# A graph layer on one core: silu and its input one step earlier, gathers split around the message subtraction, one minimum gone

## The chip, the cores and the metric

The kernel runs on one core of one Trainium2 chip. The metric is the device time of one execution in microseconds (us). The engines of the core run side by side, each through its own queue in order: TensorE (PE in the profile; PEld is its weight load), VectorE (DVE), ScalarE (ACT), GpSimd (POOL) and SyncE (SP), which issues most DMAs. They wait for one another with semaphores.

## The reference

One message passing layer over 50,000 nodes of 256 features and 75,000 edges, a GRU step, a layer norm, and a second layer norm over the residual:

```python
row, col = (edge_index[0], edge_index[1])
h = jnp.concatenate([x[row], x[col]], axis=-1)
msgs = jax.nn.silu(h @ W1.T + b1) @ W2.T + b2
agg = jax.ops.segment_sum(msgs, row, num_segments=n_nodes)
cnt = jax.ops.segment_sum(jnp.ones((row.shape[0], 1), x.dtype), row, num_segments=n_nodes)
agg = agg / (cnt + 1e-08)
gi = agg @ w_ih.T + b_ih
gh = x @ w_hh.T + b_hh
r = jax.nn.sigmoid(i_r + h_r)
z = jax.nn.sigmoid(i_z + h_z)
n = jnp.tanh(i_n + r * h_n)
x_new = (1.0 - z) * n + z * x
# layer norm of x_new with gamma and beta, then
x = _layernorm(x + layer)
```

`i_r, i_z, i_n` are the thirds of `gi`, and `h_r, h_z, h_n` those of `gh`. Inputs and outputs are float32.

## The kernel before

Stage 1 (to about 930 us of the profiled execution) prepares weights, sorts the edges into a table by their source node's tile, and computes both halves of the first product for all nodes: `xa_rows` (source half, as a high and a low part) and `xb_rows` (destination half) in HBM.

Stage 2 is a loop over NT = 391 tiles of 128 nodes. For each tile the edges lie in FAST = 2 rounds of up to 128 edges. What happens to tile c, by the names of the stages (the helper functions inside the last block):

- GpSimd: `fetch_slot` (L1260) copies the edge slots of GROUP = 3 tiles at once, so in every third step. `gather` (L1268) issues one indirect DMA for each round, which brings the destination rows of `xb_rows` into `got`.
- VectorE: `select` (L1115) builds the one-hot matrices `sel16`. ScalarE widens them (`widen_sel`, L1049). TensorE transposes `xs` and `sel16` (`transposes`), ScalarE and VectorE copy that out as a high and a low part (`x_high` L1020, `x_low` L1099, `copy_sel_t` L1055).
- TensorE `spread_sources` (L959, L960) brings each edge's source half into the bank `b_pre`, and signals `pre_done`. VectorE `add_destinations` (L1107) adds `got` and writes `pre` (`pre_ready`). ScalarE `silu` runs the activation twice, into `msg_h` (L1027) and `msg` (L1030). GpSimd `message_low` (L1281) writes the rest, `msg_l = msg - msg_h`.
- TensorE `sum_messages` (L970, L971) adds the messages of the tile's nodes into the bank `b_sum`: 256 sums, and two columns that both hold the number of edges. It waits for `sel_ready` and `msg_l_done`.
- VectorE `number` (L1161, L1162) writes the minimum of the two count columns and one into `mean`, and the count + 1e-8 into `inv`. `inverse` (L1166) takes its reciprocal. ScalarE `scale_sum` (L1066) writes the sums times that into the first 256 columns of `mean`.
- TensorE `transpose_mean` (L979) transposes `mean` in three blocks. The third holds the two columns of the counts and two of ones: with them the biases enter the gates (W2 is folded into the weights `wc`). ScalarE `mean_high` (L1014) and VectorE `mean_low` (L1093) copy this out as `mh` and `ml`.
- TensorE `hidden_gates` and `hidden_candidate` multiply x by `whh`, `input_gates` (L985, L987 and L930) multiplies the mean by `wc`; all products are three split ones (L930). `input_gates` waits for `ml_done` and signals `rz_done` and, at its end, `n_done`.
- ScalarE `gates` (L1037); VectorE `reset_gate` (L1123, waits for `trz_done` and `n_done`) and `candidate_input` (L1130); ScalarE `candidate` (L1061); GpSimd `differ` (L1275); VectorE `gated_difference` (L1136, writes `zd`) and `new_state` (L1142, writes `xn`).
- The norms: VectorE `state_stats` (L1147), `state_moments` (L1154), `norm_gamma` (L1177), `add_beta` (L1184), `residual` (L1192, writes `o_sb`), `residual_stats` (L1197), `residual_moments` (L1204), `shift_row` (L1216); GpSimd `arguments` (L1296) and `roots` (L1301); ScalarE `second_norm` (L1073), and SP stores.

The order on each engine is written out by hand. `run(eng, stages, lo, hi)` makes for every step c one pass over a list of pairs `(off, stage)` and calls the stage for tile `c + off`. So `(-1, mean_high)` works in step c on tile c - 1. An engine executes a step's list strictly from left to right, and a stage whose semaphore isn't there holds up all behind it. The lists of TensorE, which the change leaves alone, and of the three other engines:

```python
run(pe, ((-1, transpose_mean), (0, hidden_gates), (-1, input_gates), (0, sum_messages), (1, spread_sources),
         (0, hidden_candidate), (2, transposes)), -2, NT + 1)
```

A second form of the loop (`in_turn`) is there for inputs with more than 2 rounds in a tile; it isn't taken with these inputs. TensorE issues in one step 3 transposes of the mean, 6 products of `hidden_gates`, 14 of `input_gates`, 4 of `sum_messages`, 4 of `spread_sources`, 6 of `hidden_candidate` and 4 transposes: 41.

Of the kernel before, what the change touches and what calls it, by code (L numbers as in the profile page):

```python
# [29 lines left out]
ALU = mybir.AluOpType  # L30
ACT = mybir.ActivationFunctionType
AX = mybir.AxisListType

P = 128
N, D = 50000, 256
E = 75000
NT = -(-N // P)
# [7 lines left out]
FAST = 2  # L45
# [13 lines left out]
XS = 6  # L59
# [8 lines left out]
def build(nc, x, src, dst, W1, b1, W2, b2, w_ih, w_hh, b_ih, b_hh, gamma, beta, out):  # L68
    ctx = ExitStack()
    with ctx:  # L70
# [243 lines left out]
        with ExitStack() as tmp:  # L314
# [14 lines left out]
            rows = tb("rows", [P, 2, MT, D], F32)  # L329
# [323 lines left out]
        with ExitStack() as tmp:  # L653
# [16 lines left out]
            inv = tb("inv", [P, 2, 2], F32)  # L670
            mean = tb("mean", [P, 2, 3 * P], F32)
# [43 lines left out]
            b_pre, b_sum, b_n = banks[2], banks[3], banks[4:6]  # L715
# [99 lines left out]
            S = {n: sem(n) for n in names}  # L815
# [57 lines left out]
            with nc.Block() as block:  # L873
# [135 lines left out]
                def _(act):  # L1009
# [53 lines left out]
                    def scale_sum(u, c):  # L1063

                        act.wait_ge(S["inv_done"], 2 * XS * u + (2 * c + 2))
                        nc.scalar.activation(mean[:, c % 2, 0:D], b_sum[:, 0:D], ACT.Copy, scale=inv[:, 1, c % 2:c % 2 + 1]).then_inc(S["mean_ready"], 1)  # L1066

# [15 lines left out]
                    with act.If(rounds["ACT"] <= FAST):  # L1083
                        run(act, ((-1, mean_high), (1, x_high), (1, copy_sel_t), (0, silu), (-5, second_norm), (2, widen_sel), (0, put_n), (-1, gates), (-1, candidate), (0, scale_sum)), -2, NT + 5)
                    with act.Else():
# [4 lines left out]
                def _(dve):  # L1090
# [65 lines left out]
                    def number(u, c):  # L1156

                        dve.wait_ge(S["sum_done"], XS * u + (c + 1))
                        if c >= 2:
                            dve.wait_ge(S["mt_done"], XS * u + (c - 1))  # L1160
                        nc.vector.tensor_scalar(mean[:, c % 2, 2 * P:2 * P + 2], b_sum[:, D:D + 2], 1.0, None, ALU.min)  # L1161
                        nc.vector.tensor_scalar(inv[:, 0, c % 2:c % 2 + 1], b_sum[:, D:D + 1], 1e-8, None, ALU.add).then_inc(S["inv_done"], 1)  # L1162
# [76 lines left out]
                    with dve.If(rounds["DVE"] <= FAST):  # L1239
                        run(dve, ((0, add_destinations), (-1, mean_low), (-5, shift_row), (-4, residual_stats), (-4, residual_stats_there),  # L1240
                                  (-2, gated_difference), (-4, residual_moments), (2, select), (-2, new_state), (1, x_low),
                                  (-2, state_stats), (-2, state_stats_there), (-3, norm_gamma), (-2, state_moments),
                                  (-1, reset_gate), (-1, candidate_input), (0, number), (0, inverse),
                                  (-1, add_beta), (-3, residual)), -2, NT + 5)
                    with dve.Else():
# [7 lines left out]
                def _(pool):  # L1253
# [11 lines left out]

                    def gather(u, c):
                        for r in range(FAST):
                            pool.indirect_dma_start(got[:, c % 3, r * D:(r + 1) * D], None, xb_rows,  # L1268
                                                    bass.IndirectOffsetOnAxis(ap=slot[:, (c // GROUP) % 2, r, c % GROUP:c % GROUP + 1], axis=0)).then_inc(gathered[c % 3], 16)

                    def differ(u, c):
# [70 lines left out]
                    with pool.If(rounds["POOL"] <= FAST):  # L1342
                        run(pool, ((2, gather), (0, message_low), (3, slot_there), (-2, arguments), (-4, last_arguments),
                                   (-2, roots), (-4, last_roots), (-1, differ), (4, fetch_slot)), -4, NT + 5)
# [26 lines left out]
```

## Time and profile before

| | |
|---|---|
| time, median of 3 runs | 3489.03 us (3488.51 to 3489.52) |
| profiled execution | 3490.07 us |
| its span, first to last instruction | 3488.1 us |
| mean granted TensorE clock, share of full | 0.995 |
| busy: PE, DVE, POOL, ACT | 3382.0, 3181.3, 2619.7, 2384.7 us |
| tiles of the loop | 391 |

All durations come from this one profiled execution. A timeline row gives the start, the busy time, the engine, the line and the tile names; an instruction may start a little before the one ahead of it on its engine has ended, so distances from start to start say what an engine really spends. The name in brackets is what ended the idle time ahead of an instruction. "issue" is time in which the engine waited for nothing that the profile shows. The ends of matmuls are modelled, and the chain of waits counts each matmul from the end of the one before.

### The profile page before, as it was taken

To read this page: it belongs to the slowest core of one execution; us is meant where nothing else is said; L and a number is where in the kernel's file an instruction comes from. 1 tells how busy PE (TensorE), PEld (TensorE's weight loads), DVE (VectorE), ACT (ScalarE), POOL (GpSimd) and SP (SyncE) were. 2 spreads that over 40 slices of the span, in tenths; PEclk is the share of its full clock that TensorE was granted. 3 is DMA by queue.
4 is the path that set the end of the run, shared out by engine and by line. 5 is a ranking of instruction groups with operands and counts; after the bars stand their busy time and mean duration, and the time that the engine had idled before them with its cause. 6 is when DMAs were issued, how large, how long until landed. Compare 5 with 4: busy or idle time off the path is not lost.

```text
span 3488.1 us, 90607 instructions
## 1 busy us (share of the span) xinstructions
PE 3382.0 (97%) x22746; PEld 2987.1 (86%) x22747; DVE 3181.3 (91%) x10589; ACT 2384.7 (68%) x5982; POOL 2619.7 (75%) x3189
## 2 busy tenths in 40 slices
PE   6999999999799999999999999999999999999997
PEld 5888888888688888888888888888888888888886
DVE  5888888888599999999999999999999999999998
ACT  4666666666477777777777777777777777777775
POOL 3666666666578777777878777877787878787876
PEclk9999999999899999999999999999999999999999
DMA  5666666666434333333434343433334343434342
GB/s 172 237 236 241 236 240 238 235 235 238 149 119 124 119 122 120 122 122 120 124 120 124 118 124 119 125 119 122 121 119 125 118 125 118 125 118 125 118 124 81
DMA packets 271311, 517.70 MB, mean 148 GB/s; under 512 B 55334, under 2 KB 157766, under 8 KB 258856
## 3 DMA queue, kind: packets, MB, share of 16 engines
q1 hardware_dynamic: 214984, 414.38, 35.8%
q0 software_dynamic: 56288, 102.89, 9.8%
q8 instruction: 14, 0.23, 0.0%
q14 instruction: 25, 0.20, 0.0%
HBM read 311.44 MB, written 205.62 MB: 148 GB/s over the span
## 4 chain that ended last, share of the span: by engine, by line
PE 71%; issue 1%; DVE 1%; ACT 0%; DMA 0%; POOL 0%; SPq 0%; DVEq 0%; ACTq 0%; POOLq 0%
PE bank L930 47%; PE bank L970 5%; PE bank L979 4%; PE bank L960 3%; PE bank L959 3%; PE bank L971 3%; PE bank L985 3%; PE bank L919 2%; PE bank L987 1%; PE bank L921 1%; DVE sb_xn L1142 0%; DMA sb_part<-xa_rows 0%; DVE sb_o_sb L1192 0%; DVE sb_u_sb L1123 0%; POOL sb_rstd L1301 0%
## 5 line engine op out<-in xcount | busy, mean ns | idle before, releaser
L1268 POOL DMA_INDIRECT sb_got<-xb_rows,sb_slot x782 | 793.2, 1014 | 195.6 <-issue 192.6
L630 POOL DMA_INDIRECT edge_table<-sb_pay,sb_index x586 | 576.0, 983 | 196.3 <-issue 189.9
L930 PE MATMUL bank<-sb_whh,sb_xh 128*128 128x512 f32 (+1 forms) x3128 | 708.7, 348 | 0.0
L930 PE MATMUL bank<-sb_wc,sb_mh 128*128 128x512 f32 (+1 forms) x3128 | 681.1, 339 | 0.0
L1281 POOL TENSOR_TENSOR sb_msg_l<-sb_msg,sb_msg_h 128x512 fp32r<-128x512 f32 x391 | 534.5, 1367 | 63.0 <-ACT sb_msg L1030 50.0
L930 PEld LDWEIGHTS bank<-sb_wc,sb_mh 128*128 128x128 f32 x3128 | 508.3, 188 | 74.2
L930 PEld LDWEIGHTS bank<-sb_whh,sb_xh 128*128 128x128 f32 x3128 | 479.3, 190 | 35.9
L1061 ACT ACTIVATE sb_cand<-sb_cand_in 128x256 f32<-128x256 f32 x391 | 163.5, 418 | 382.6 <-DVE sb_cand_in L1130 382.6
L930 PE MATMUL bank<-sb_wc,sb_ml 128*128 128x512 f32 (+1 forms) x1564 | 402.7, 338 | 0.0
L1014 ACT ACTIVATE sb_mh<-bank 128x384 fp32r<-128x384 f32 x391 | 192.7, 493 | 307.1 <-PE bank L979 307.1
L930 PE MATMUL bank<-sb_whh,sb_xl 128*128 128x512 f32 (+1 forms) x1564 | 401.7, 338 | 0.0
L1275 POOL TENSOR_TENSOR sb_diff<-sb_xs,sb_cand 128x256 f32<-128x256 f32 x391 | 287.1, 734 | 133.0 <-ACT sb_cand L1061 132.8
L1192 DVE SCALAR_TENSOR_TENSOR sb_o_sb<-sb_g_sb,sb_rstd,sb_xbeta 128x256 f32<-128x256 f32 x391 | 355.2, 909 | 0.0
L1301 POOL TENSOR_TENSOR sb_rstd<-sb_arg,sb_columns 128x2 f32<-128x2 f32 (+1 forms) x393 | 285.0, 725 | 30.7
L548 DVE CUSTOM_DVE_ANT_0 sb_scratch<-bank,sb_onehot 128x392 f16<-128x392 f32 x586 | 304.5, 556 | 0.0
L930 PEld LDWEIGHTS bank<-sb_wc,sb_ml 128*128 128x128 f32 x1564 | 267.5, 188 | 36.4
L408 PE MATMUL bank<-sb_w1b,sb_xt_high 128*128 128x256 f32 x1564 | 297.6, 312 | 0.0
L494 ACT ACTIVATE sb_rows<-bank 128x256 f32<-128x256 f32 x391 | 150.5, 385 | 212.4 <-PE bank L408 212.4
L930 PEld LDWEIGHTS bank<-sb_whh,sb_xl 128*128 128x128 f32 x1564 | 267.1, 188 | 33.2
L561 DVE TENSOR_TENSOR sb_parts<-bank,sb_parts 128x256 fp32r<-128x256 f32 x391 | 165.9, 424 | 115.6 <-ACT sb_parts L501 106.3
L1107 DVE TENSOR_TENSOR sb_pre<-bank,sb_got 128x512 f32<-128x512 f32 x391 | 265.0, 678 | 3.9 <-PE bank L960 3.9
L970 PE MATMUL bank<-sb_msg_h,sb_sel 128*128 128x258 f32 x782 | 232.5, 319 | 35.1 <-issue 32.4
(149 smaller groups left out, 9524.4 us busy)
## 6 DMA issues: line engine op xcount, KB each, us to landing
sb_part<-xa_rows SPq DMA_DIRECT2D x390, 256.0 KB, 2.8
xa_rows<-sb_parts SPq DMA_DIRECT2D x97, 1024.0 KB
sb_xs<-in_x_dram SPq DMA_DIRECT2D x390, 128.0 KB, 2.0
out_dram<-sb_out_sb SPq DMA_DIRECT2D x390, 128.0 KB, 2.3
sb_x<-in_x_dram SPq DMA_DIRECT2D x97, 512.0 KB
xb_rows<-sb_rows SPq DMA_DIRECT2D x97, 512.0 KB, 2.7
sb_got<-xb_rows,sb_slot POOLq DMA_INDIRECT x782, 3.5
edge_table<-sb_pay,sb_index POOLq DMA_INDIRECT x586
```

The source lines that it names most:

```text
L408: last = nc.tensor.matmul(row_bank[q % 2][:, 0:D], xt[:, q % 2, d, :], w[:, d, :], start=False, stop=(n == 5), skip_group_check=True)
L548: nc.vector.tensor_tensor_reduce(out=scratch[:, half, :], in0=rank_bank[half][:, 0:NW], in1=onehot[:, q, half, :], scale=1.0, scalar=0.0, ...
L630: pool.indirect_dma_start(table, bass.IndirectOffsetOnAxis(ap=index[:, c % 2, n:n + 1], axis=0), pay[:, c % 2, n:n + 1], None, bounds_chec ...
L930: mm = nc.tensor.matmul(bank, left(k), right[:, k, a:z], start=first and n == 0, stop=last and n == 5, skip_group_check=put)
L970: nc.tensor.matmul(b_sum[:, 0:D + 2], sel[:, c % 3, r, :], msg_h[:, c % 2, r, :], start=(r == 0), stop=False)
L1014: nc.scalar.activation(mh[:, c % 2, :], b_mean[:, 0:3 * P], ACT.Copy).then_inc(S["mh_done"], 1)
L1107: nc.vector.tensor_tensor(pre[:, c % 2, :], b_pre[:, :], got[:, c % 3, :], ALU.add).then_inc(S["pre_ready"], 1)
L1192: nc.vector.scalar_tensor_tensor(out=o_sb[:, c % 3, :], in0=g_sb[:, c % 2, :], scalar=rstd[:, c % 3, 0:1], in1=xbeta[:, c % 3, :], op0=ALU ...
L1268: pool.indirect_dma_start(got[:, c % 3, r * D:(r + 1) * D], None, xb_rows, bass.IndirectOffsetOnAxis(ap=slot[:, (c // GROUP) % 2, r, c % G ...
L1275: nc.gpsimd.tensor_tensor(diff[:, c % 2, :], xs[:, c % XS, :], cand[:, c % 2, :], ALU.subtract).then_inc(S["diff_done"], 1)
L1281: nc.gpsimd.tensor_tensor(msg_l[:, c % 2, :, :], msg[:, :, :], msg_h[:, c % 2, :, 0:D].bitcast(F32), ALU.subtract).then_inc(S["msg_l_done" ...
L1301: nc.gpsimd.tensor_tensor(rstd[:, c % 3, k], arg[:, c % 3, k], columns[:, 0:2][:, k], ALU.pow).then_inc(S["rstd_done"], 1)
```

## The change

Four things:

1. ScalarE: `silu` leaves its place after `copy_sel_t`, where it worked on tile c, and stands last in the step, on tile c + 1.
2. VectorE: `add_destinations` leaves the head of the step, where it worked on tile c, and stands behind `inverse` and ahead of `add_beta` and `residual`, on tile c + 1.
3. GpSimd: the two indirect DMAs of `gather` are two stages, and `message_low` stands between them instead of behind both.
4. VectorE's minimum of the counts and one (L1161) and its wait are gone. ScalarE's `scale_sum` covers 258 columns instead of 256, so that the two count columns hold the count times the reciprocal of (count + 1e-8). The wait for `mt_done` goes to ScalarE.

```diff
--- before.py
+++ after.py
@@ -1063,7 +1063,9 @@
                     def scale_sum(u, c):
 
                         act.wait_ge(S["inv_done"], 2 * XS * u + (2 * c + 2))
-                        nc.scalar.activation(mean[:, c % 2, 0:D], b_sum[:, 0:D], ACT.Copy, scale=inv[:, 1, c % 2:c % 2 + 1]).then_inc(S["mean_ready"], 1)
+                        if c >= 2:
+                            act.wait_ge(S["mt_done"], XS * u + (c - 1))
+                        nc.scalar.activation(mean[:, c % 2, 0:D + 2], b_sum[:, 0:D + 2], ACT.Copy, scale=inv[:, 1, c % 2:c % 2 + 1]).then_inc(S["mean_ready"], 1)
 
                     def second_norm(u, c):
 
@@ -1081,7 +1083,7 @@
                         nc.scalar.activation(m_msg[:, :], m_pre[:, :], ACT.Silu).then_inc(S["m_silu_done"], 1)
 
                     with act.If(rounds["ACT"] <= FAST):
-                        run(act, ((-1, mean_high), (1, x_high), (1, copy_sel_t), (0, silu), (-5, second_norm), (2, widen_sel), (0, put_n), (-1, gates), (-1, candidate), (0, scale_sum)), -2, NT + 5)
+                        run(act, ((-1, mean_high), (1, x_high), (1, copy_sel_t), (-5, second_norm), (2, widen_sel), (0, put_n), (-1, gates), (-1, candidate), (0, scale_sum), (1, silu)), -2, NT + 5)
                     with act.Else():
                         in_turn(act, (widen_sel, put_n, x_high, copy_sel_t, silu, further, scale_sum, mean_high, gates, candidate,
                                       second_norm), further)
@@ -1156,9 +1158,6 @@
                     def number(u, c):
 
                         dve.wait_ge(S["sum_done"], XS * u + (c + 1))
-                        if c >= 2:
-                            dve.wait_ge(S["mt_done"], XS * u + (c - 1))
-                        nc.vector.tensor_scalar(mean[:, c % 2, 2 * P:2 * P + 2], b_sum[:, D:D + 2], 1.0, None, ALU.min)
                         nc.vector.tensor_scalar(inv[:, 0, c % 2:c % 2 + 1], b_sum[:, D:D + 1], 1e-8, None, ALU.add).then_inc(S["inv_done"], 1)
 
                     def inverse(u, c):
@@ -1237,11 +1236,11 @@
                         dve.wait_ge(m_free, q + 1)
 
                     with dve.If(rounds["DVE"] <= FAST):
-                        run(dve, ((0, add_destinations), (-1, mean_low), (-5, shift_row), (-4, residual_stats), (-4, residual_stats_there),
+                        run(dve, ((-1, mean_low), (-5, shift_row), (-4, residual_stats), (-4, residual_stats_there),
                                   (-2, gated_difference), (-4, residual_moments), (2, select), (-2, new_state), (1, x_low),
                                   (-2, state_stats), (-2, state_stats_there), (-3, norm_gamma), (-2, state_moments),
                                   (-1, reset_gate), (-1, candidate_input), (0, number), (0, inverse),
-                                  (-1, add_beta), (-3, residual)), -2, NT + 5)
+                                  (1, add_destinations), (-1, add_beta), (-3, residual)), -2, NT + 5)
                     with dve.Else():
                         in_turn(dve, (select, x_low, add_destinations, further, number, inverse, mean_low, reset_gate,
                                       candidate_input, gated_difference, new_state, state_stats, state_stats_there, apart, state_moments,
@@ -1263,10 +1262,16 @@
 
                         pool.wait_ge(S["slot_ready"], group_there(u, c))
 
-                    def gather(u, c):
-                        for r in range(FAST):
+                    def gather(u, c, rows=range(FAST)):
+                        for r in rows:
                             pool.indirect_dma_start(got[:, c % 3, r * D:(r + 1) * D], None, xb_rows,
                                                     bass.IndirectOffsetOnAxis(ap=slot[:, (c // GROUP) % 2, r, c % GROUP:c % GROUP + 1], axis=0)).then_inc(gathered[c % 3], 16)
+
+                    def gather_first(u, c):
+                        gather(u, c, (0,))
+
+                    def gather_second(u, c):
+                        gather(u, c, (1,))
 
                     def differ(u, c):
                         pool.wait_ge(S["cand_done"], XS * u + (c + 1))
@@ -1340,7 +1345,7 @@
                         nc.gpsimd.tensor_tensor(m_low[:, :], m_msg[:, :], m_high[:, 0:D].bitcast(F32), ALU.subtract).then_inc(S["m_low_done"], 1)
 
                     with pool.If(rounds["POOL"] <= FAST):
-                        run(pool, ((2, gather), (0, message_low), (3, slot_there), (-2, arguments), (-4, last_arguments),
+                        run(pool, ((2, gather_first), (0, message_low), (2, gather_second), (3, slot_there), (-2, arguments), (-4, last_arguments),
                                    (-2, roots), (-4, last_roots), (-1, differ), (4, fetch_slot)), -4, NT + 5)
                     with pool.Else():
                         in_turn(pool, (fetch_slot, slot_there, apart, gather, message_low, further, differ,
```

## Rows read from the trace of the kernel before

**Rows 1.** The page, part 1: busy time, share of the span, instructions.

```profile
PE 3382.0 (97%) x22746; PEld 2987.1 (86%) x22747; DVE 3181.3 (91%) x10589; ACT 2384.7 (68%) x5982; POOL 2619.7 (75%) x3189
```

**Rows 2.** Stretches: us, busy (x instructions) per engine, PE clock, DMA share, GB/s.

```profile
2200.00:3000.00 800.00, 788.88 (x5059) 695.80 (x5057) 765.20 (x2469) 581.99 (x1359) 638.02 (x782) 1.00 0.40 122
```

**Rows 3.** Waits, 1100 to 3400 us: us in total, times, longest us.

```profile
PEld bank L970 <- issue: 60.8, 178, 1.7
```

**Rows 4.** Chain of waits, 2200 to 2240 us: start us, us, what.

```profile
2202.73 0.19 issue
...
2209.35 0.26 PE bank L970
...
2215.69 0.26 PE bank L970
```

**Rows 5.** Timeline, DVE: start us, us, engine, line, operation, out<-in, count.

```profile
2209.45 0.42 DVE L1123 SCALAR_TENSOR_TENSOR sb_u_sb<-sb_trz,bank 128x256 f32<-128x256 f32 x1
...
2209.91 0.42 DVE L1130 SCALAR_TENSOR_TENSOR sb_cand_in<-sb_u_sb,bank 128x256 f32<-128x256 f32 x1
...
2210.25 0.15 DVE L1161 TENSOR_SCALAR sb_mean<-bank 128x2 f32<-128x2 f32 x1
...
2210.32 0.15 DVE L1162 TENSOR_SCALAR sb_inv<-bank 128x1 f32<-128x1 f32 x1
...
2210.50 0.16 DVE L1166 RECIPROCAL sb_inv<-sb_inv 128x1 f32<-128x1 f32 x1
2210.58 0.42 DVE L1184 TENSOR_TENSOR sb_xbeta<-sb_xs,bank 128x256 f32<-128x256 f32 x1
...
2211.79 0.68 DVE L1107 TENSOR_TENSOR sb_pre<-bank,sb_got 128x512 f32<-128x512 f32 x1
...
2212.39 0.41 DVE L1093 TENSOR_TENSOR sb_ml<-bank,sb_mh 128x256 fp32r<-128x256 f32 x1
```

**Rows 6.** Timeline, DVE, the rest of that period.

```profile
2213.29 0.42 DVE L1136 SCALAR_TENSOR_TENSOR sb_zd<-sb_trz,sb_diff 128x256 f32<-128x256 f32 x1
...
2215.54 0.18 DVE L1154 BATCH_NORM_AGGREGATE sb_mv<-sb_stats 128x2 f32<-128x6 f32 x1
```

**Rows 7.** Timeline, ACT, the same period, with [idle before <-releaser].

```profile
2210.70 0.47 ACT L1066 ACTIVATE sb_mean<-bank,sb_inv 128x256 f32<-128x256 f32 x1
...
2211.85 0.49 ACT L1014 ACTIVATE sb_mh<-bank 128x384 fp32r<-128x384 f32 x1 [0.68 <-PE bank L979]
...
2212.76 0.65 ACT L1027 ACTIVATE sb_msg_h<-sb_pre 128x512 fp32r<-128x512 f32 x1
...
2213.29 0.64 ACT L1030 ACTIVATE sb_msg<-sb_pre 128x512 f32<-128x512 f32 x1
...
2213.81 0.61 ACT L1073 ACTIVATE sb_out_sb<-sb_o_sb,sb_shift,sb_rstd 128x256 f32<-128x256 f32 x1
```

**Rows 8.** Timeline, POOL: the period before, and the same period.

```profile
2201.62 1.20 POOL L1281 TENSOR_TENSOR sb_msg_l<-sb_msg,sb_msg_h 128x512 fp32r<-128x512 f32 x1
...
2211.75 1.01 POOL L1268 DMA_INDIRECT sb_got<-xb_rows,sb_slot  x1 [0.16 <-issue]
```

**Rows 9.** Timeline, POOL, a period with a slot copy.

```profile
2217.20 0.73 POOL L1275 TENSOR_TENSOR sb_diff<-sb_xs,sb_cand 128x256 f32<-128x256 f32 x1 [0.35 <-ACT sb_cand L1061]
...
2218.44 1.02 POOL L1268 DMA_INDIRECT sb_got<-xb_rows,sb_slot  x1 [0.17 <-issue]
```

**Rows 10.** Timeline near the end of the span, POOL beside DVE.

```profile
3464.65 1.19 POOL L1281 TENSOR_TENSOR sb_msg_l<-sb_msg,sb_msg_h 128x512 fp32r<-128x512 f32 x1 [2.15 <-ACT sb_msg L1030]
3464.66 1.46 DVE L1142 SCALAR_TENSOR_TENSOR sb_xn<-sb_zd,sb_cand 128x256 f32<-128x256 f32 x1
```

**Rows 11.** Timeline, 1421 to 1427 us, POOL beside DVE.

```profile
1422.37 1.10 POOL L1268 DMA_INDIRECT sb_got<-xb_rows,sb_slot  x1 [0.30 <-issue]
...
1422.95 2.04 DVE L1142 SCALAR_TENSOR_TENSOR sb_xn<-sb_zd,sb_cand 128x256 f32<-128x256 f32 x1
```

**Rows 12.** Line 1142, 1200 to 3200 us: duration ns min/median/max.

```profile
L1142 DVE SCALAR_TENSOR_TENSOR sb_xn<-sb_zd,sb_cand x309: 414/418/2043, 1202.1 to 3199.1; 128x256 f32<-128x256 f32 x155
```


## The prediction

> **What bounds the kernel now.** I read the page first for the busiest engines: TensorE 97%, VectorE 91% of the span, ScalarE 68%, GpSimd 75% [rows 1]. Then the stretches, because the share over the span mixes an edge stage with the long tile loop. In 800 us of the loop TensorE is busy 789 us at full granted clock and VectorE 765 us [rows 2]. One tile issues 41 matmuls and transposes, so 5059 of them are 123.4 tiles, and a tile takes 800 / 123.4 = 6.48 us. There are NT = 391 tiles. Both engines have almost no room: any detour between them longer than a few tenths shows in the time.
>
> The waits say what little TensorE loses: 178 times it waits ahead of L970, sum_messages, 60.8 us in all over 2300 us, or 0.34 us in every second tile [rows 3]. The view calls it "issue"; I read it as the wait for GpSimd's msg_l, since there msg_l ends at 2201.62 + 1.20 = 2202.82 [rows 8] and L970 starts at 2202.92, behind the gap [rows 4]. The change takes that wait away (below); at 391 / 2 times 0.34 it is worth 67 us at most.
>
> For the rest I set the clock of one period by the chain of waits. Let N be the moment at which TensorE has ended the last product of input_gates(c-1), which is n_done(c-1). In the period that I use N = 2209.35 and the next N is 2215.69, 6.34 us on; the period before began at 2202.73 and took 6.62, with the "issue" gap in it [rows 4].
>
> **The move of silu and add_destinations.** This decides the case. The new order makes a closed circle of one period, which I walk from N, with start-to-start distances where a later instruction follows an earlier one on its engine.
>
> 1. VectorE. reset_gate starts at N+0.10, since it waits for n_done; candidate_input 0.46 later, number 0.34 later [rows 5]. All three still stand ahead of add_destinations in VectorE's queue. The minimum, L1161, went 0.07 ahead of the addition L1162; it is gone, so the addition starts at N+0.90. The reciprocal follows 0.18 later, the next instruction 0.08 after that [rows 5]. So add_destinations(c+1) starts at N+1.16 and ends 0.68 later [rows 5], at N+1.84. The other things it waits for are earlier: its bank (pre_done) is ready when sum_messages and spread_sources are through, eight short matmuls that are done by N+0.96, and its gathers were issued more than a period before.
> 2. ScalarE. The mean's scaling, L1066, ends at 2211.17 = N+1.82 [rows 7]; two more columns on 256 in 0.47 us are 0.004 us. Then silu(c+1), which waits for pre: I take 0.03 for the hand-over, which puts it at N+1.87. The first activation takes 0.53 until the second may start, and the second 0.52 until the next instruction [rows 7]. So mean_high(c), the first stage of the next step, can't start before N+2.92. Now it starts at 2211.85 = N+2.50, after 0.68 us of idle time [rows 7]. That idle time looks like free room for silu, and is too small: silu needs 1.05 us and can't start before N+1.87.
> 3. Back to TensorE. mean_high start to mean_low start is 2212.39 - 2211.85 = 0.54 [rows 5, 7], and mean_low start to the next N is 2215.69 - 2212.39 = 3.30 [rows 4, 5]. Nothing in this last piece waits for anything but itself in the traced period.
>
> The circle: 0.10 + 0.46 + 0.34 + 0.18 + 0.08 + 0.68 + 0.03 + 1.05 + 0.54 + 3.30 = 6.76 us. TensorE can't run a tile faster than that, whatever slack the others have. Against 6.48 that is +0.28 us, 391 x 0.28 = 109 us. The 67 us of the msg_l wait are already in this, as 6.48 contains them: TensorE exchanges a wait ahead of L970 in half the tiles for one ahead of L985 in every tile (mean_low(c) for input_gates).
>
> **What GpSimd does to it.** msg_l now comes early: silu's second part ends at N+2.40+0.64 = N+3.04, and message_low stands behind the first gather instead of both. the gather starts 0.16 behind differ, at N+2.40, and ends at N+3.41 [rows 8]. So message_low runs from N+3.44 to N+4.64, at 1.19 to 1.2 us [rows 10]. VectorE's mean_low starts at N+3.46 (circle), and gated_difference (zd) 0.90 behind it [rows 5, 6], at N+4.36: inside message_low. It has two inputs in SBUF. Such an instruction stands still while GpSimd's operation runs: xn, started beside msg_l, takes 1.46 us instead of 0.42, and ends 0.28 after msg_l does [rows 10]. So zd ends at N+4.92, 0.14 late. Does this reach the circle? L1154, the last one ahead of reset_gate, starts 3.15 behind mean_low [rows 5, 6]; one more 0.09 and the 0.14 give N+6.84 for reset_gate, while the circle asks for it at N+6.86. No: it is just covered. If that cover is gone each 0.1 us costs 39 us in all.
>
> Every third tile has a slot copy. There the gather starts at 2218.44, and differ ended at 2217.93, 0.51 before [rows 9] instead of 0.16 [rows 8]. So message_low ends 0.35 later, at N+4.99, zd at N+5.27, 0.49 late, and reset_gate starts at N+7.19, 0.33 later than the circle asks. Such a tile takes 7.09. Mean: (2 x 6.76 + 7.09) / 3 = 6.87 us.
>
> The rows show the standstill with xn, not with zd, so I bound it: nothing (6.76 per tile) or one more delay of 0.1 in each tile where the select behind zd meets the second gather (6.97). I take 6.87, because the same pair of engines with the same kinds of operands is what [rows 10] shows.
>
> The Trainium skill ("SBUF — State Buffer", Who interferes with whom) says that VectorE with two SBUF inputs and GpSimd hold a shared port pair exclusively for a whole instruction; by it zd waits, and the sum is the one taken. The trace agrees, with the 1.46 us.
>
> **The other parts.** The minimum: 0.07 off the circle, 27 us, already counted. ACT's added wait on mt_done(c-2) is for transposes a period back; behind it stand only the scaling and silu. Its two new columns cost 391 x 0.004 = 1.5 us if open, and they lie ahead of a wait for pre, so nothing. The mean's layout for the transposes is unchanged. The o of residual now starts at N+2.11 or so and meets differ for little, so VectorE gets back some 0.4 us per tile; it stands idle ahead of mean_low instead, so that is worth nothing. GpSimd's second gather comes some 2 us later against what it feeds, a period ahead of its reader: hidden. Behind the moved silu stand mean_high, x_high, copy_sel_t and the gates; the last has gained room.
>
> **Sum.** (6.87 - 6.48) x 391 = 152 us on the profiled execution's own 3490.07 us (span 3488.1) gives 3642. The median of the runs shown, 3489.03, is 1 us below; nothing follows from that. Stages outside the loop are not touched.
>
> **Rivals.**
> A, the circle alone, zd not held up: 3490 + 109 = 3599. It belongs to the forecast's mechanism; with it the forecast's own range is 3595 to 3690.
> B, the other side: silu fits into ScalarE's idle time after all, so mean_high stays at N+2.50, and the msg_l wait vanishes. Every tile is then like the short one, 6.34: (6.48 - 6.34) x 391 = 55 us less, 3435. It decides at the end of silu: pre would have to start 0.42 us before N+1.16. For it speaks the idle 0.68 us [rows 7]; against it, reset_gate can't start before N and three instructions stand between. 0.06; with 0.04 for a mixture that comes out within 0.2%.
> C, xn is held up by the second gather as well. In two places the trace has an xn of 2.04 us, begun inside a gather that ran 1.10 [rows 11]. Now the second gather starts right behind msg_l, at about N+4.8, and xn at about N+5.2. Held until the gather's end at N+5.8 it ends near N+6.08 instead of N+5.63: 0.45 more in every tile, 7.31, and (7.31 - 6.48) x 391 = 325 us, 3815. Against it: over 309 tiles xn has a median of 418 ns [rows 12], although it is issued while or right after the gather runs. 0.07.
> D, shift_row, a tensor_scalar, now begins (N+3.80) inside msg_l; it did not before, so no row shows that pair. If it is held until N+4.64 VectorE runs 0.84 behind, a tile takes 7.43 and one with a slot copy 7.78, mean 7.55: 3490 + 418 = 3908. The Trainium skill ("SBUF — State Buffer", Who interferes with whom) counts tensor_scalar among the instructions that can take the shared pair; this one has a single element per partition. 0.03.
>
> **Chances.** Forecast with A: 0.76, predicted time 3642. Slower by less than A: 0.04. B: 0.06, same 0.04. C 0.07, D 0.03. About 0.2% is what a measurement of this kernel can tell from no change. Range 3590 to 3725: the forecast and A, and the part of C in which only some tiles are hit. Faster 0.06, same 0.04, slower 0.90.
>
> **What the profile will show.** Right: ScalarE's idle time ahead of mean_high (L1014) is gone, and L1027 waits for L1107; TensorE waits for mean_low ahead of L985, about 0.4 to 0.5 us in nearly every tile, and no longer ahead of L970; VectorE idles ahead of L1093; zd (L1136) is longer than 0.42. Wrong: L985 without a wait (B); L1142 well over 0.42 in most tiles (C); L1216 over 0.2 (D); zd at 0.42 (A). A granted clock below 1.0 in the loop would add a cost that is not in the sum.

## The result and the profile after

The changed kernel takes 3641.89 us (median of 3 runs, 3641.53 to 3642.63), against 3489.03 before: a ratio of 1.0438, 95% interval 1.0415 to 1.0462. It is 153 us slower; 3642 was forecast. The total hides misses that cancel, so the profile is worth reading in full.

The page of the changed kernel: busy time, and two groups (busy, mean ns of one | idle time before, and who ended it).

```profile
PE 3478.4 (96%) x22746; PEld 2950.3 (81%) x22747; DVE 3050.2 (84%) x10198; ACT 2450.2 (67%) x5982; POOL 2544.0 (70%) x3189
...
L1095 DVE TENSOR_TENSOR sb_ml<-bank,sb_mh 128x256 fp32r<-128x256 f32 x391 | 165.9, 424 | 342.6 <-ACT sb_mh L1014 342.6
...
L1138 DVE SCALAR_TENSOR_TENSOR sb_zd<-sb_trz,sb_diff 128x256 f32<-128x256 f32 x391 | 263.8, 675 | 19.0 <-POOL sb_diff L1280 0.2
```

The instructions of TensorE are the same in number, in a longer span [rows 1]. VectorE has lost its minimum and most of residual's standstill, and it waits 342.6 us ahead of mean_low. zd takes 675 ns on average instead of 0.42 us [rows 6]. The same stretch of the loop as in [rows 2]:

```profile
2200.00:3000.00 800.00, 772.73 (x4766) 645.49 (x4765) 680.61 (x2211) 567.36 (x1279) 578.33 (x737) 1.00 0.38 115
```

4766 instructions at 41 a tile are 116.2 tiles, so a tile takes 6.88 us instead of 6.48, at full granted clock in both. 0.40 x 391 = 156 us is the whole loss. The waits (us in total, times, longest us), 1100 to 3500 us:

```profile
DVE sb_ml L1095 <- ACT sb_mh L1014: 304.8, 349, 0.9
...
PEld bank L985 <- DVE sb_ml L1095: 210.7, 348, 0.7
...
PE bank L985 <- DVE sb_ml L1095: 53.8, 290, 0.2
```

The wait ahead of L970 [rows 3] is gone from this view; in its place stands one ahead of L985 in 348 tiles, nearly all of the stretch, 0.6 us each on the weight load. The timeline of one period (start us, us, engine, line), which stands for [rows 4 to 8]; mean_low is now L1095, add_destinations L1109, reset_gate L1125, message_low L1286, zd L1138:

```profile
2208.53 0.40 PE L930 MATMUL bank<-sb_wc,sb_ml 128*128 128x256 f32 x2
...
2209.18 0.39 DVE L1125 SCALAR_TENSOR_TENSOR sb_u_sb<-sb_trz,bank 128x256 f32<-128x256 f32 x1
...
2209.60 0.42 DVE L1132 SCALAR_TENSOR_TENSOR sb_cand_in<-sb_u_sb,bank 128x256 f32<-128x256 f32 x1
...
2209.94 0.15 DVE L1161 TENSOR_SCALAR sb_inv<-bank 128x1 f32<-128x1 f32 x1
...
2210.12 0.17 DVE L1165 RECIPROCAL sb_inv<-sb_inv 128x1 f32<-128x1 f32 x1
...
2210.29 0.69 DVE L1109 TENSOR_TENSOR sb_pre<-bank,sb_got 128x512 f32<-128x512 f32 x1
...
2211.01 0.63 ACT L1027 ACTIVATE sb_msg_h<-sb_pre 128x512 fp32r<-128x512 f32 x1 [0.18 <-DVE sb_pre L1109]
...
2212.07 0.47 ACT L1014 ACTIVATE sb_mh<-bank 128x384 fp32r<-128x384 f32 x1
...
2212.58 0.42 DVE L1095 TENSOR_TENSOR sb_ml<-bank,sb_mh 128x256 fp32r<-128x256 f32 x1 [0.87 <-ACT sb_mh L1014]
2212.64 1.20 POOL L1286 TENSOR_TENSOR sb_msg_l<-sb_msg,sb_msg_h 128x512 fp32r<-128x512 f32 x1
...
2212.92 0.20 DVE L1215 TENSOR_SCALAR sb_shift<-sb_mv,sb_rstd 128x1 f32<-128x1 f32 x1
...
2213.06 0.50 PE L985 MATMUL bank<-sb_gi_bias,sb_mh 128*128 128x512 f32 x1 [0.23 <-DVE sb_ml L1095]
...
2213.49 0.65 DVE L1138 SCALAR_TENSOR_TENSOR sb_zd<-sb_trz,sb_diff 128x256 f32<-128x256 f32 x1
...
2215.39 0.40 PE L930 MATMUL bank<-sb_wc,sb_ml 128*128 128x256 f32 x2
...
2215.96 0.17 DVE L1156 BATCH_NORM_AGGREGATE sb_mv<-sb_stats 128x2 f32<-128x6 f32 x1
```

The end of TensorE's last product of input_gates is 2208.53 + 0.40 = 2208.93, that of the next 2215.39 + 0.40 = 2215.79. reset_gate starts at 2209.18, 0.25 behind its n_done: it doesn't wait for TensorE, it comes late out of VectorE's queue. From there the circle runs along the forecast path: add_destinations at 2210.29 (1.11 behind reset_gate, as in every third tile, those with a slot copy; 1.05 to 1.06 in the others), silu at 2211.01, mean_high at 2212.07 with no idle time ahead of it, mean_low at 2212.58, ahead of which VectorE was idle for 0.87 us. Then zd, begun at 2213.49 inside message_low, takes 0.65.

Here and below, the time of a tile is counted from one add_destinations to the next. One tile in six is longer. There the slot copy is held up (timeline, the tile that ends at 2237.93):

```profile
2231.69 0.48 DVE L1191 SCALAR_TENSOR_TENSOR sb_o_sb<-sb_g_sb,sb_rstd,sb_xbeta 128x256 f32<-128x256 f32 x1
2231.76 0.46 POOL L1259 COPY sb_slot<-sb_slots 128x12 int32 x1
...
2233.04 0.42 DVE L1095 TENSOR_TENSOR sb_ml<-bank,sb_mh 128x256 fp32r<-128x256 f32 x1 [0.87 <-ACT sb_mh L1014]
...
2233.47 1.20 POOL L1286 TENSOR_TENSOR sb_msg_l<-sb_msg,sb_msg_h 128x512 fp32r<-128x512 f32 x1
...
2233.95 1.01 DVE L1138 SCALAR_TENSOR_TENSOR sb_zd<-sb_trz,sb_diff 128x256 f32<-128x256 f32 x1
```

residual (L1191, two inputs in SBUF) began 0.07 ahead of the copy, the copy took 0.46 instead of 0.19, the gather and message_low came 0.4 later against mean_low, and zd took 1.01 us. Counted over the timeline from 1000 to 3600 us, 63 of 378 zd took over 0.9 us, all in tiles with a copy, and 63 of the 126 copies took over 0.3.

### The profile page after: what moved, and what is told of

The parts are those of the page before. It is cut to its first block, busy times and chain, and to the rows that moved or that the text cites. A ratio compares the mean times of both kernels' runs of the same rounds, so it can differ in the third digit from the quotient of the medians.

```text
span 3640.9 us, 90153 instructions
## 1 busy us (share of the span) xinstructions
PE 3478.4 (96%) x22746; PEld 2950.3 (81%) x22747; DVE 3050.2 (84%) x10198; ACT 2450.2 (67%) x5982; POOL 2544.0 (70%) x3189
## 4 chain that ended last, share of the span: by engine, by line
DVE 39%; issue 27%; ACT 6%; DVEq 1%; ACTq 1%; PE 1%; DMA 0%; POOL 0%; SPq 0%; POOLq 0%
DVE sb_pre L1109 8%; ACT sb_mh L1014 5%; DVE sb_stats L1149 4%; DVE sb_u_sb L1125 4%; DVE sb_stats L1196 4%; DVE sb_xn L1144 4%; DVE sb_g_sb L1176 3%; DVE sb_sel L1117 3%; DVE sb_shift L1215 2%; DVE sb_mv L1203 2%; DVE sb_inv L1161 2%; DVE sb_mv L1156 1%; ACT sb_msg L1030 1%; DVE sb_xl L1101 1%; DVE sb_zd L1138 1%
## 5 line engine op out<-in xcount | busy, mean ns | idle before, releaser
L1286 POOL TENSOR_TENSOR sb_msg_l<-sb_msg,sb_msg_h 128x512 fp32r<-128x512 f32 x391 | 468.7, 1199 | 17.3 <-ACT sb_msg L1030 6.6
L1095 DVE TENSOR_TENSOR sb_ml<-bank,sb_mh 128x256 fp32r<-128x256 f32 x391 | 165.9, 424 | 342.6 <-ACT sb_mh L1014 342.6
L1301 POOL TENSOR_TENSOR sb_arg<-sb_mv,sb_columns 128x2 f32<-128x2 f32 (+1 forms) x393 | 75.1, 191 | 516.9 <-DVE sb_mv L1156 513.0
L1049 ACT ACTIVATE sb_sel<-sb_sel 128x256 fp32r<-128x256 f16 x391 | 163.5, 418 | 322.2 <-DVE sb_sel L1117 322.2
L1027 ACT ACTIVATE sb_msg_h<-sb_pre 128x512 fp32r<-128x512 f32 x391 | 248.0, 634 | 58.0 <-DVE sb_pre L1109 26.6
L1138 DVE SCALAR_TENSOR_TENSOR sb_zd<-sb_trz,sb_diff 128x256 f32<-128x256 f32 x391 | 263.8, 675 | 19.0 <-POOL sb_diff L1280 0.2
```

The lines of the kernel that those rows point to most:

```text
L1027: nc.scalar.activation(msg_h[:, c % 2, :, 0:D], rows_of_pre, ACT.Silu)
L1138: nc.vector.scalar_tensor_tensor(out=zd[:, c % 2, :], in0=trz[:, c % 2, D:2 * D], scalar=1.0, in1=diff[:, c % 2, :], op0=ALU.add, op1=ALU. ...
L1286: nc.gpsimd.tensor_tensor(msg_l[:, c % 2, :, :], msg[:, :, :], msg_h[:, c % 2, :, 0:D].bitcast(F32), ALU.subtract).then_inc(S["msg_l_done" ...
```

## The experiments

My theory: silu in its new place closes a circle over VectorE, ScalarE and TensorE, and on top of it message_low holds up VectorE's instructions with two inputs in SBUF. The first four runs take the changed kernel and put back or shift one thing; runs 5 to 7 make one part of the change alone in the kernel before, run 8 moves the copy in the changed kernel, and runs 9 and 10 look for a better order. All compute the whole reference. Waits and counts are from the profile of the run named. Ratios are to the kernel before on the same chip.

**1. silu back.**

```diff
-(1, copy_sel_t), (-5, second_norm), ..., (0, scale_sum), (1, silu)
+(1, copy_sel_t), (0, silu), (-5, second_norm), ..., (0, scale_sum)
```

> The changed kernel with silu alone back in its old place on ScalarE (tile c, behind copy_sel_t); VectorE and GpSimd keep the new order, and the minimum stays away. Theory (silu ahead of mean_high closes a circle of one tile: VectorE reset_gate to add_destinations, silu, mean_high, mean_low, TensorE): the circle is open, mean_high starts right behind the mean transposes again, and TensorE has no wait ahead of L985. The time falls at least to that of before, 3489 us; down to about 3420 (a tile of 6.3 us) if GpSimd's message_low doesn't hold up a two-input instruction of VectorE. That is the open point: message_low now starts as soon as silu ends, about 2.15 us behind the mean transposes, where new_state (xn) stands 2.2 us behind them. If it is held for the whole 1.2 us in every tile, up to 3600. Rival (the new order on VectorE or GpSimd is what costs): about 3642, unchanged.

Measured: 3445.91 us, ratio 0.9868 (0.985 to 0.9886). Silu's place alone costs 3642 - 3446 = 196 us, and the other parts together gain 43. Waits of this run, 1100 to 3400 us:

```profile
ACT sb_mh L1014 <- PE bank L979: 269.2, 361, 1.0
...
PEld bank L970 <- issue: 16.6, 61, 1.0
...
PEld bank L985 <- DVE sb_ml L1095: 9.4, 60, 0.2
```

mean_high waits for TensorE's transposes again, and what is left ahead of L970 and L985 is 26 us. The feared collision did not come: new_state (xn) and message_low begin within 0.02 us of each other in nearly every tile, and xn was never held (none of 377 over 0.6 us); message_low was, with a median of 1.48 us instead of 1.20, and had nearly the room. The rival falls.

**2. Gathers back** to one stage ahead of message_low.

```diff
-run(pool, ((2, gather_first), (0, message_low), (2, gather_second), (3, slot_there),
+run(pool, ((2, gather), (0, message_low), (3, slot_there),
```

> The changed kernel with GpSimd's old order alone (both gathers, then message_low). Theory (VectorE's two-input instructions stand still while message_low runs): message_low now runs 1.3 us later than in the changed kernel, no longer over gated_difference (zd at 0.42 us again) but over new_state, which begins some 0.3 us behind message_low's start and is held to its end: xn grows from 0.41 to about 1.1 us in nearly every tile, VectorE reaches reset_gate about 0.4 to 0.5 us later than in the changed kernel, a tile takes about 7.3 us and the kernel 3800 us (3750 to 3850). Rival (only the circle over silu matters, the shared access is covered or small): no slower than 3642, and if the delay of zd was the only thing beyond the circle, 3556.

Measured: 4090.17 us, ratio 1.1712 (1.1691 to 1.1733). The rival falls, but my size and my victim were wrong too. Timeline, POOL beside DVE:

```profile
2233.11 0.95 POOL L1267 DMA_INDIRECT sb_got<-xb_rows,sb_slot  x1 [0.30 <-issue]
...
2233.69 1.89 DVE L1138 SCALAR_TENSOR_TENSOR sb_zd<-sb_trz,sb_diff 128x256 f32<-128x256 f32 x1
2234.08 1.21 POOL L1286 TENSOR_TENSOR sb_msg_l<-sb_msg,sb_msg_h 128x512 fp32r<-128x512 f32 x1
```

zd starts 0.58 us into the second gather, before message_low, and is held until message_low ends, 1.89 us in all. 310 of 379 zd were held (over 0.5 us), and 62 times select; xn twice. This is the picture of [rows 11], in nearly every tile, and mean_low to reset_gate has a median of 4.71 us instead of 3.45. An instruction of VectorE can be caught inside a gather when message_low stands right behind it.

**3. The minimum back,** with its wait.

```diff
-nc.scalar.activation(mean[:, c % 2, 0:D + 2], b_sum[:, 0:D + 2], ACT.Copy, ...)
+nc.scalar.activation(mean[:, c % 2, 0:D], b_sum[:, 0:D], ACT.Copy, ...)
+nc.vector.tensor_scalar(mean[:, c % 2, 2 * P:2 * P + 2], b_sum[:, D:D + 2], 1.0, None, ALU.min)
```

> The changed kernel with the minimum back on VectorE and ScalarE scaling 256 columns again. Theory (the instructions between reset_gate and add_destinations lie on the circle): 0.07 to 0.08 us more in each of 391 tiles, 27 to 31 us: 3669 to 3673 us. Rival (VectorE idles 0.87 us ahead of mean_low in every tile, so one small instruction more costs nothing): 3642.

Measured: 3643.5 us, ratio 1.0434 (1.0415 to 1.0453): no difference to 1.0438. Taken alone this speaks for the rival, but the tiles say otherwise. reset_gate to add_destinations has a median of 1.12 us in tiles without a copy, against 1.05 in the changed kernel, and these tiles take 6.89 instead of 6.82: the 0.07 is on the circle. What balanced it are the long tiles, of which a single one is left (63 in the changed kernel). Timeline:

```profile
2211.17 0.16 DVE L1168 RECIPROCAL sb_inv<-sb_inv 128x1 f32<-128x1 f32 x1
...
2211.34 0.69 DVE L1109 TENSOR_TENSOR sb_pre<-bank,sb_got 128x512 f32<-128x512 f32 x1
...
2212.20 0.19 POOL L1262 COPY sb_slot<-sb_slots 128x12 int32 x1
2212.27 0.48 DVE L1194 SCALAR_TENSOR_TENSOR sb_o_sb<-sb_g_sb,sb_rstd,sb_xbeta 128x256 f32<-128x256 f32 x1
```

With the minimum, residual starts behind the copy and no longer ahead of it; the copy takes 0.19 and message_low comes in time. 0.07 x 391 = 27 us against (7.19 - 6.82) / 6 x 391 = 24 us.

**4. zd first.**

```diff
-run(dve, ((-1, mean_low), (-5, shift_row), ..., (-4, residual_stats_there), (-2, gated_difference), (-4, residual_moments), (2, select),
+run(dve, ((-2, gated_difference), (-1, mean_low), (-5, shift_row), ..., (-4, residual_stats_there), (2, select), (-4, residual_moments),
```

> The changed kernel with gated_difference moved to the head of VectorE's step, into the 0.87 us of idle time ahead of mean_low and so ahead of message_low; select and residual_moments change places, so that the latter stands behind another instruction. Theory (the changed kernel's tile ends over VectorE: mean_low to reset_gate takes 3.45 us there, of which zd is 0.20 held up in most tiles and 0.6 in every sixth, and TensorE's own way is 3.21 + 0.1): zd falls to 0.42, VectorE's way is shorter than TensorE's, a tile takes 1.06 + 2.29 + 3.31 = 6.66 us and the kernel about 3556 us. Rival (the hold-up of zd is covered by TensorE in ordinary tiles, as predicted; only the long tiles lose by it): 3600 or above. A second rival (the circle has nothing to do with zd): 3642.

Measured: 3584.27 us, ratio 1.0264 (1.0246 to 1.0282), 58 us less than the changed kernel. Both rivals fall. Timeline:

```profile
2210.87 0.42 DVE L1138 SCALAR_TENSOR_TENSOR sb_zd<-sb_trz,sb_diff 128x256 f32<-128x256 f32 x1
...
2211.83 0.42 DVE L1095 TENSOR_TENSOR sb_ml<-bank,sb_mh 128x256 fp32r<-128x256 f32 x1 [0.54 <-ACT sb_mh L1014]
2211.87 1.20 POOL L1286 TENSOR_TENSOR sb_msg_l<-sb_msg,sb_msg_h 128x512 fp32r<-128x512 f32 x1
...
2212.93 0.42 DVE L1117 TENSOR_SCALAR sb_sel<-sb_lane,sb_slot 128x128 f16<-128x128 f16 x2 [0.22 <-DVE sb_stats L1196]
...
2215.14 0.42 DVE L1125 SCALAR_TENSOR_TENSOR sb_u_sb<-sb_trz,bank 128x256 f32<-128x256 f32 x1
```

zd takes 0.42 in VectorE's idle time. mean_low to reset_gate is 2215.14 - 2211.83 = 3.31, TensorE's own way to the hundredth. The 28 us missing from 3556: the mean tile is 6.73 instead of 6.66. Some 0.04 of that is reset_gate to add_destinations, on average 1.10 instead of 1.06, since candidate_input starts 0.46 behind a reset_gate that had to wait for TensorE, and 0.42 behind one that came late out of the queue. The other 0.03 is mean_low to reset_gate, on average 3.34: in every sixth tile, the one with the late message_low, select took some 0.78 us and reset_gate came late (63 tiles). In this order select ends right behind message_low in every tile (0.06 to 0.15 us), so it waits for it; the view names residual_stats for the 0.22 us ahead of L1117.

**5. silu alone,** moved in the kernel before.

```diff
-(0, silu), (-5, second_norm), ..., (0, scale_sum)
+(-5, second_norm), ..., (0, scale_sum), (1, silu)
```

> The kernel before with silu alone moved (last in ScalarE's step, on tile c + 1). VectorE still adds the destinations at the head of the next step, behind residual. Theory (circle from reset_gate over VectorE's queue, silu, mean_high and mean_low): add_beta and residual now lie on it too. From the rows of before: add_destinations starts 2211.79 - 2209.35 = 2.44 us behind n_done instead of 1.16; then 0.71 to silu, 1.05 for silu, 0.54 to mean_low, 3.21 to the next n_done: 7.95 us a tile, about 4065 us (4020 to 4120). Rival (moving silu early is harmless by itself, the changed kernel loses through its other parts): 3489, or less.

Measured once: 4124.89 us, 3492.06 before beside it. Timeline:

```profile
2209.39 0.86 DVE L1192 SCALAR_TENSOR_TENSOR sb_o_sb<-sb_g_sb,sb_rstd,sb_xbeta 128x256 f32<-128x256 f32 x1
...
2210.18 0.68 DVE L1107 TENSOR_TENSOR sb_pre<-bank,sb_got 128x512 f32<-128x512 f32 x1
...
2210.89 0.63 ACT L1027 ACTIVATE sb_msg_h<-sb_pre 128x512 fp32r<-128x512 f32 x1 [1.33 <-DVE sb_pre L1107]
...
2212.45 0.42 DVE L1093 TENSOR_TENSOR sb_ml<-bank,sb_mh 128x256 fp32r<-128x256 f32 x1 [1.60 <-ACT sb_mh L1014]
```

silu waits for add_destinations behind residual, and mean_low behind silu. A tile without a copy takes 7.97 us, against 7.95 worked out; every third, with a copy ahead of its zd, 8.33, because the copy took 0.39 and zd, then, 0.93. Here, each third tile pays for its copy; that third is most of the difference to 4065 ((8.33 - 7.97) / 3 x 391 = 47 of 60 us).

**6. add_destinations alone,** moved in the kernel before.

```diff
-run(dve, ((0, add_destinations), (-1, mean_low), ...
+run(dve, ((-1, mean_low), ..., (0, inverse), (1, add_destinations), (-1, add_beta), ...
```

> The kernel before with add_destinations alone moved (behind inverse, tile c + 1); silu, the gathers and the minimum as before. Theory: no circle is closed, VectorE does the same work, and residual is held up by differ for a little less (0.83 instead of 0.91 us in the run with silu back). message_low still comes behind both gathers, so TensorE's wait for it ahead of L970 stays: between 3450 and 3489, I say 3480. Rival (the place of add_destinations is what gained in the run with silu back): 3446.

Measured: 3461.78 us, ratio 0.9917 (0.9901 to 0.9934). It gains more than I said. residual takes 0.48 us on average, not 0.91 (in the timeline it starts 0.68 us behind differ's start, in the kernel before 0.06 behind it, and was held), and TensorE's wait ahead of L970 falls from 60.8 us to 23.3. Which of the two makes the gain wasn't tried apart.

**7. The minimum alone,** taken out of the kernel before with its wait; ScalarE scales 258 columns.

```diff
-nc.vector.tensor_scalar(mean[:, c % 2, 2 * P:2 * P + 2], b_sum[:, D:D + 2], 1.0, None, ALU.min)
```

> The kernel before with the minimum alone gone (ScalarE scales 258 columns, and has the wait for the mean transposes two tiles back). VectorE has hardly any idle time in the kernel before, and mean_low starts right behind add_destinations in about half of the tiles. Theory (VectorE's queue is part of the bound there): between 0 and 0.07 us a tile less, 3461 to 3489 us, most likely about 3480. Rival (the bound is TensorE with its wait for msg_l alone): 3489. If the earlier start of VectorE's instructions changes which engine gets the shared access first, it can come out above 3489.

Measured: 3511.07 us, ratio 1.0066 (1.0053 to 1.0078): slower by 23 us, with less work. The case that I had named last is the true one. Timeline, POOL beside DVE:

```profile
1014.72 1.12 POOL L1267 DMA_INDIRECT sb_got<-xb_rows,sb_slot  x1 [0.30 <-issue]
...
1015.32 2.04 DVE L1144 SCALAR_TENSOR_TENSOR sb_xn<-sb_zd,sb_cand 128x256 f32<-128x256 f32 x1
...
1015.85 1.21 POOL L1280 TENSOR_TENSOR sb_msg_l<-sb_msg,sb_msg_h 128x512 fp32r<-128x512 f32 x1
```

xn began 0.60 us into a gather that message_low followed at once, and was held for 2.04 us. 21 of 375 xn were held, against 2 of 378 in the kernel before [rows 11]; (21 - 2) x 1.6 = 30 us, more than the difference. Why this order catches xn more often wasn't settled; the place inside the gather at which it starts doesn't tell it (last section).

**8. The copy behind** the second gather, in the changed kernel.

```diff
-(2, gather_second), (3, slot_there), (-2, arguments), ..., (-1, differ), (4, fetch_slot)
+(2, gather_second), (3, slot_there), (4, fetch_slot), (-2, arguments), ..., (-1, differ)
```

> The changed kernel with GpSimd's slot copy behind the second gather, where GpSimd is idle, instead of behind differ. Theory (the long tiles of 7.19 us, one in six, are those where VectorE's residual starts just ahead of the copy and holds it up to 0.46 us, so that message_low and zd come 0.4 later): they vanish, all tiles take about 6.82, 0.37 / 6 x 391 = 24 us less: 3618 us. Rival (the long tiles come from something else that happens every six tiles, such as the loop's branch): 3642.

Measured: 3625.24 us, ratio 1.0384 (1.0366 to 1.0401), 17 us less. The tiles of 7.19 are gone (one of 379 over 6.95). Those with a copy take 6.92 and the others 6.80, a mean of 6.84 and not 6.82, which is the 7 us missing.

**9. Two inputs first.** The kernel of run 1, with zd, new_state and select right behind mean_low.

```diff
-(-1, mean_low), (-5, shift_row), (-4, residual_stats), ..., (-2, gated_difference), ..., (2, select), (-2, new_state), (1, x_low),
+(-1, mean_low), (-2, gated_difference), (-2, new_state), (2, select), (-5, shift_row), (-4, residual_stats), ..., (1, x_low),
```

> The kernel of the run with silu back (3446 us), and on VectorE gated_difference, new_state and select right behind mean_low, so that all instructions with two inputs in SBUF, and select, are through before GpSimd's message_low starts; x_low stands between residual_stats and residual_moments. Theory: message_low takes 1.20 us instead of 1.49 in nearly every tile, as nothing holds it up, TensorE's rest of the wait ahead of L970 (16.6 us in that run) goes, a tile takes 6.30 instead of 6.37 us and the kernel about 3418. Rival (message_low has room there and TensorE is the bound): 3446, unchanged.

Measured: 3516.56 us, ratio 1.0071 (1.0054 to 1.0088): slower than run 1 by 71 us, although message_low takes 1.19 us as planned. Its waits name what I had overlooked:

```profile
ACT sb_out_sb L1075 <- DVE sb_shift L1215: 33.3, 144, 2.7
```

ScalarE's second_norm (L1075) waits for shift_row, and behind it stand widen_sel, put_n and gates, for which reset_gate waits. By the medians over the tiles second_norm starts 1.70 us behind mean_low instead of 1.43 in run 1, gates (L1037) 3.04 instead of 2.75, and reset_gate 3.65 instead of 3.41.

**10. The same with shift_row early.**

```diff
+(-1, mean_low), (-5, shift_row), (-2, gated_difference), (2, select), (-2, new_state), (-4, residual_stats), ..., (1, x_low), (-4, residual_moments),
```

> The kernel of the run with silu back (3446 us), with VectorE's order mean_low, shift_row, gated_difference, select, new_state, residual_stats, x_low, residual_moments: what shares GpSimd's access comes before message_low as in the run with these first (3517 us), but shift_row keeps its early place and no instruction stands right behind the one whose result it needs. Theory for that slow run (shift_row came too late, second_norm waited for it at the head of ScalarE's second half, so that gates and with it reset_gate came late): second_norm doesn't wait, message_low takes 1.20 us, and the time is 3425 to 3446 us. Rival (message_low's early end or the early two-input instructions are themselves what costs): about 3517.

Measured: 3417.33 us, ratio 0.9801 (0.9788 to 0.9813), the fastest version and 2% below the kernel before. Waits, 1100 to 3400 us:

```profile
POOL sb_msg_l L1286 <- ACT sb_msg L1030: 343.1, 364, 2.2
...
PEld bank L985 <- DVE sb_ml L1095: 8.8, 50, 1.3
...
PEld bank L970 <- issue: 1.1, 1, 1.1
```

TensorE's wait for msg_l is down to one case, second_norm waits for shift_row once (0.6 us) and starts 1.43 us behind mean_low again, and a tile takes 6.30 us. That this run also has select between zd and new_state is part of its edit; the two weren't tried apart.

## Why the prediction was right, and where it was not

**The circle over silu: the path right, its last leg too long.** reset_gate to add_destinations was forecast at 1.06 us and has a median of 1.06 (1.11 in every third tile); add_destinations to mean_low 0.68 + 0.03 + 1.05 + 0.54 = 2.30, measured 2.29. Undoing silu's place opens the circle (run 1), making it alone closes a longer one of 7.97 us (run 5). The last leg, mean_low to the end of input_gates, was mis-sized: 3.30 forecast, 3.21 measured (below). With it the circle alone is 0.10 + 1.06 + 2.29 + 3.21 = 6.66 us and costs (6.66 - 6.48) x 391 = 70 us, not 109.

**"No: it is just covered": wrong.** This is the step that failed. I gave zd a delay of 0.14 in an ordinary tile and let it end 0.02 us short of the circle. It was 0.20 (zd at 0.62, median), and TensorE's side was shorter than I took it: mean_low to the next end of input_gates is 2215.79 - 2212.58 = 3.21 us, not 3.30. The 3.30 came from a period of the kernel before in which TensorE was still busy ahead of L985. Timeline of the kernel before, PE:

```profile
2213.04 0.40 PE L985 MATMUL bank<-sb_gi_bias,sb_mh 128*128 128x512 f32 x1
...
2215.28 0.40 PE L930 MATMUL bank<-sb_wc,sb_ml 128*128 128x256 f32 x2
```

L985 starts there 0.65 us behind mean_low (2212.39), with no idle time ahead of it, and 0.48 behind it where TensorE waited for it (2213.06 - 2212.58). So 0.17 of the 3.30 was queueing and not a latency; the products behind L985 took 2.73 us instead of 2.64, which gives 0.09 of it back. So the bound of an ordinary tile is VectorE's way from mean_low to reset_gate, 3.45 us, against 3.21 + 0.10 = 3.31 by TensorE, and zd is in the circle in every tile. Run 4 shows both: without the hold-up the way is 3.31, and 58 us are gone.

**"Every third tile has a slot copy" and pays 0.33: mis-sized.** Half of the copies took 0.19 us and delayed nothing. The other half were held up by residual, and their tiles take 7.19 us. Run 8 takes them away.

The sums: forecast (2 x 6.76 + 7.09) / 3 = 6.87. Measured (5 x 6.82 + 7.19) / 6 = 6.88. 0.06 too little in ordinary tiles, and 0.05 too much for the copies (0.33 / 3 forecast, 0.37 / 6 found). The ordinary tile itself holds two misses that cancel in part: the circle without zd 0.10 too long, and zd's hold-up put at nothing where it is worth 0.14. In the sum as it was measured the circle is 70 us, and the hold-ups by message_low are nearly all of the other 86. That the total is met to 1 us is luck; what was sound is the path of the circle, and that it costs.

**The minimum, "27 us, already counted": half right.** It is on the circle (run 3), but as an edit it is worth nothing here and costs 23 us in the kernel before (run 7), where more xn were then held.

**GpSimd's order.** I took the second gather's lateness as hidden, and the profile shows no wait for it. What I didn't price is that the change needs this part: with the rest of the change and the gathers in one piece the kernel takes 4090 us (run 2).

**Rivals.** B is refuted: mean_high had no idle time. C, xn held by the second gather, did not occur (no xn over 0.6 us in 378), though the effect itself is real (runs 2 and 7). D is refuted: shift_row ran inside message_low, from 2212.92, in 0.20 us, as in the kernel before outside it; over all tiles 0.20 to 0.21. A, zd not held, is refuted by its 0.62.

The zd that is held ends with message_low. The Trainium skill ("SBUF — State Buffer", Who interferes with whom) has the shared port pair as an exclusive lock, for which a VectorE instruction with two SBUF inputs contends with a GpSimd instruction that reads SBUF. The trace agrees for zd, xn and message_low, with 0.62, 1.46 and 1.48 us. In runs 2 and 7 the VectorE instruction began ahead of message_low, inside the gather, and still stood until message_low's end; which of the two GpSimd instructions held it isn't shown.

## What to carry to other kernels

Idle time on an engine is no free room for a stage: ask when the stage's input is ready and what stands behind it in the queue, and walk the dependences once around the loop; the sum is a floor that no slack elsewhere lowers. Take the legs of such a circle from places where the next engine was waiting, as a distance read where work was queued is too long. And where instructions of VectorE and GpSimd hold each other up, first look in the trace which of the two is held in each pair: taking out an instruction of 0.07 us cost 23 us here, and a good order puts all that can be held up ahead of the long GpSimd instruction.

## What the runs showed that I had not expected

A VectorE instruction is held not only while message_low runs: begun some 0.6 us into an indirect gather with message_low right behind it, it stood until message_low's end, 1.6 to 2.1 us in all (zd and select in run 2, xn in run 7). None that began within 0.35 us of such a gather's start was held. But in the kernel before, 79 xn that began at 0.58 to 0.60 us were not held, and 2 were. What decides between them wasn't settled, nor which part of the gather it is.

The hold-up goes both ways: message_low itself grew from 1.20 to 1.48 us when xn started beside it, and a slot copy from 0.19 to 0.46 us. The starts in the trace don't tell which of two loses when they are that close: in run 1 xn begins 0.01 us behind message_low (median) and message_low is the longer one, in [rows 10] it begins 0.01 us behind too, and xn is.

candidate_input, which needs reset_gate's result, starts 0.45 to 0.46 us behind it where reset_gate had waited, and 0.42 us where it came straight out of the queue.
